# Edge attributes handed over transposed, and one run of 509 columns loaded per group of four edge tiles

**Profiler page.** How to read it: one execution, slowest core, us unless ns; L and a number is a source line. 1 busy time by engine, 2 the same in 40 slices (tenths; PEclk the granted TensorE clock), 3 DMA queues, 4 the chain that set the end, 5 groups by cost and what they waited for, 6 DMA issues and landing times. The chain is left out here.

```text
span 1147.9 us, 21509 instructions
## 1 busy us (share of the span) xinstructions
PE 826.4 (72%) x5377; PEld 673.2 (59%) x5377; DVE 919.5 (80%) x3861; ACT 786.6 (69%) x2095; POOL 767.8 (67%) x810
## 2 busy tenths in 40 slices
PE   3688787878788777877864687776777677667770
PEld 2577776777687767777742355555555455445550
DVE  6778989989989999999876799887778777666650
ACT  2899989989889899999821576654555555555550
POOL 6777766667767676676000777777777777777774
PEclk9999989989989999999975698978887887886665
DMA  5577878888877888888542333432333333232210
GB/s 164 185 265 253 289 250 282 259 275 258 282 252 237 276 264 289 270 291 272 195 147 68 104 121 103 120 94 89 101 101 92 91 101 99 88 87 77 83 53 27
DMA packets 138728, 199.56 MB, mean 174 GB/s; under 512 B 23890, under 2 KB 94679, under 8 KB 138608
## 3 DMA queue, kind: packets, MB, share of 16 engines
q1 hardware_dynamic: 113392, 149.31, 39.6%
q0 software_dynamic: 25216, 48.88, 15.0%
HBM read 110.50 MB, written 90.42 MB: 175 GB/s over the span
## 5 line engine op out<-in xcount | busy, mean ns | idle before, releaser
L632 POOL DMA_INDIRECT x1s<-x_rows,gx x197 | 193.7, 983 | 145.3 <-DVE gx L1414 85.5
L602 POOL DMA_INDIRECT xs<-in_x,gsrc x197 | 187.8, 953 | 103.6 <-issue 50.6
L639 POOL DMA_INDIRECT out_x<-xdst,sidx x197 | 194.6, 988 | 60.0 <-issue 58.8
L608 POOL DMA_INDIRECT xdst<-in_x,gdst x197 | 188.6, 958 | 60.0 <-issue 60.0
L938 ACT ACTIVATE nnorm<-xn,nmr,rstd 128x128 f32<-128x128 f32 x392 | 161.1, 482 | 4.6 <-DVE nmr L1221 4.6
L737 PE MATMUL bank<-src_w,hT 128*128 128x128 f32 x784 | 110.8, 286 | 62.3 <-DVE xn L1262 53.9
L896 PEld LDWEIGHTS bank<-msg,same 128*128 128x128 f32 x394 | 75.2, 226 | 119.2 <-issue 107.5
L737 PEld LDWEIGHTS bank<-src_w,hT 128*128 128x128 f32 x784 | 98.2, 197 | 70.7 <-ACT hT L976 54.2
L896 PE MATMUL bank<-msg,same 128*128 128x128 f32 x394 | 96.3, 332 | 57.1 <-ACT msg L1066 34.2
L976 ACT ACTIVATE hT<-bank 128x512 f32<-128x512 f32 (+1 forms) x198 | 110.4, 580 | 20.6 <-PE bank L691 16.7
L1501 DVE BATCH_NORM_STATS2 stats<-x1s 128x6 f32<-128x128 f32 x197 | 42.9, 279 | 94.4 <-DMA x1s<-x_rows,gx 94.4
(11 more groups left out here) (197 smaller groups left out, 2296.3 us busy)
## 6 DMA issues: line engine op xcount, KB each, us to landing
xn<-in_x SPq DMA_DIRECT2D x49, 512.0 KB
x_rows<-xn SPq DMA_DIRECT2D x49, 512.0 KB
out_x<-xn SPq DMA_DIRECT2D x49, 512.0 KB
edge_attr_transposed<-eaT SPq DMA_DIRECT2D x49, 256.0 KB
drow<-mirrored_dst SPq DMA_DIRECT2D x98, 128.0 KB, 3.4
x_rows<-xdst SPq DMA_DIRECT2D x49, 256.0 KB
eaT<-edge_attr_transposed SPq DMA_DIRECT2D x49, 256.0 KB
eab<-in_edge_attr SPq DMA_DIRECT2D x48, 256.0 KB
```

The source lines that it names most:

```text
L602: pool.indirect_dma_start(xs[:, b, t, :], None, x, bass.IndirectOffsetOnAxis(gsrc[:, k:k + 1], 0)).then_inc(got_src[b], 16)
L608: pool.indirect_dma_start(xdst[:, k, :], None, x, bass.IndirectOffsetOnAxis(gdst[:, k:k + 1], 0)).then_inc(got_dst[b], 16)
L632: pool.indirect_dma_start(x1s[:, r, t, :], None, x1_rows, bass.IndirectOffsetOnAxis(gx1[:, k:k + 1], 0)).then_inc(got_x1[r], 16)
L639: pool.indirect_dma_start(out, bass.IndirectOffsetOnAxis(sidx[:, k:k + 1], 0), xdst[:, k, :], None, bounds_check=N - 1, oob_is_err=False). ...
```

**Old kernel.**

| what | value |
|---|---|
| median of the times | 1151.4 us |
| the profiled execution's own time | 1150.03 us |
| its span in the profile | 1147.9 us |
| TensorE busy (matmul) | 826.4 us (72%) |
| VectorE busy | 919.5 us (80%) |
| ScalarE busy | 786.6 us (69%) |
| GpSimd busy | 767.8 us (67%) |
| VectorE's tenths in 40 slices | 6778989989989999999876799887778777666650 |
| ScalarE's tenths | 2899989989889899999821576654555555555550 |
| TensorE's tenths | 3688787878788777877864687776777677667770 |
| busy share of the DMA engines, tenths | 5577878888877888888542333432333333232210 |

**Task.**

```python
h = relu(layernorm(x))
# layer 0: attention over the edges that end in a node
hw, rh = h @ w.T, edge_attr @ w_r.T
e = leaky_relu(hw[src] @ a0 + hw[dst] @ a1 + rh @ a2)
alpha = softmax of e over the edges with one dst
agg = segment_sum(alpha * (hw[src] + rh), dst)
x = x + relu(where(deg > 0, agg + hw @ loop_w, hw))
# layer 1: filters made from the same edge attributes
h = relu(layernorm(x))
W = ssp(ssp(edge_attr @ w1.T + b1) @ w2.T + b2)     # ssp = softplus - log 2
x = x + segment_sum((h[src] @ fc1_w.T) * W, dst)
```

**Modification.** The host hands over the edge attributes with the features as rows (`ea_t`, 128 x 25000). A group's four tiles cover 4 x 127 = 508 edges, so with the one edge before the group there are 509 columns. They are loaded once for the group in each pass ("half"), with no transpose, no eviction and no copy in DRAM, and tile t reads the columns from t x 127 on, 128 of them. The load into a buffer of the first pass now waits for the last product that reads that buffer.

```diff
+    EC = ET * TE + 1
+    def columns(g):
+        return nt(g) * TE + 1
+    def column_loads(g):
+        return g // 2 + 1 + (g % 2 == 0)
...
-        ea_dram = nc.dram_tensor("edge_attr_transposed", [GE, P, EG], F32, kind="Internal").ap()
...
-        eab = sa("eab", [P, 2, ET, D])
-        eaT = sa("eaT", [P, 2, EG])
+        eaT = sa("eaT", [P, 2, EC])
...
+            def load_columns(tile, g, loaded):
+                last = min(ET * g * TE + columns(g) - 1, E)
+                if g == 0:
+                    sp.dma_start(tile[:, 0, 0:1], ea_t[:, 0:1], allow_slow_non_contiguous=True).then_inc(loaded[0], 16)
+                    sp.dma_start(tile[:, 0, 1:last + 1], ea_t[:, 0:last]).then_inc(loaded[0], 16)
+                else:
+                    first = ET * g * TE - 1
+                    sp.dma_start(tile[:, g % 2, 0:last - first], ea_t[:, first:last]).then_inc(loaded[g % 2], 16)
             def load_edges(g):
-                b, n = g % 2, nt(g)
-                wait(sp, s_tp, turned(g - 2, 2) if g >= 2 else 0)
...
-                    sp.dma_start(eab[:, b, 0:n, :],
-                                 bass.AP(ea.tensor, first * D, [[D, P], [TE * D, n], [1, D]])).then_inc(ea_in[b], 16)
...
+                wait(sp, s_mg, products(g - 2, 3) if g >= 2 else 0)
+                load_columns(eaT, g, ea_in)
...
-            def store_ea(g):
-                if 0 <= g < GE:
-                    sp.wait_ge(s_te, turned(g, 2))
-                    sp.dma_start(ea_dram[g, :, 0:nt(g) * P], eaT[:, g % 2, 0:nt(g) * P]).then_inc(ea_out[g % 2], 16)
...
                 if 2 <= c + 2 < GE:
                     load_edges(c + 2)
-                store_ea(c)
                 store_nodes(c - 1)
...
-                    sp.dma_start(eaT2[:, b, 0:n], ea_dram[g, :, 0:n]).then_inc(et_in[b], 16)
+                    load_columns(eaT2, g, et_in)
...
-            nc.gpsimd.memset(eab[:, :, :, :], 0.0).then_inc(s_zero, 1)
...
-            def turn_ea(g):
-                b, first = g % 2, 16 * (ET - 1 if g % 2 == 0 else 0)
-                pe.wait_ge(ea_in[b], 16 * (g // 2 + 1) + first)
-                turn(g, 2, lambda t: eab[:, b, t, :])
...
-                pe.wait_ge(s_te, turned(g, 1 if r % 2 == 0 else 2))
+                if r % 2 == 0:
+                    pe.wait_ge(s_te, turned(g, 1))
+                else:
+                    pe.wait_ge(s_te, turned(g, 0))
+                    pe.wait_ge(ea_in[g % 2], 16 * column_loads(g))
...
-                        last = pe.matmul(o, eaT[:, g % 2, tile], rel_w[:, :], start=False, stop=True)
+                        last = pe.matmul(o, eaT[:, g % 2, t * TE:t * TE + P], rel_w[:, :], start=False, stop=True)
...
-                        last = pe.matmul(FB2[:, t * D:(t + 1) * D], act1[:, g % 2, t * P:(t + 1) * P], w2_t[:, :],
+                        last = pe.matmul(FB2[:, t * D:(t + 1) * D], act1[:, g % 2, t * TE:t * TE + P], w2_t[:, :],
...
-                if i == 2 and g >= 2:
-                    act.wait_ge(s_mg, products(g - 2, 3))
-                    act.wait_ge(ea_out[g % 2], 16 * (g // 2))
...
-                evict(c, 2)
...
+        if name == "edge_attr_128":
+            a = np.ascontiguousarray(a.T)
```

More of the change, by code:

```diff
@@ L43, in wait, with gnn_kernel @@
         eng.wait_ge(sem, value)
-def gnn_kernel(nc, x, src, dst, ea, w, w_r, att_w, loop_w, fc1_w, w1, b1, w2, b2, out):
+def gnn_kernel(nc, x, src, dst, ea_t, w, w_r, att_w, loop_w, fc1_w, w1, b1, w2, b2, out):
     N = x.shape[0]
@@ L251, in gnn_kernel @@
         h1T = sc("h1T", [P, EG])
-        eaT2 = sc("eaT2", [P, 2, EG])
-        soft1 = sc("soft1", [P, EG])
-        act1 = sc("act1", [P, 2, EG])
+        eaT2 = sc("eaT2", [P, 2, EC])
+        soft1 = sc("soft1", [P, EC])
+        act1 = sc("act1", [P, 2, EC])
         soft2 = sc("soft2", [P, EG])
@@ L282, in gnn_kernel @@
         s_const = sem("constants_made")
-        s_zero = sem("edge_attr_zeroed")
         s_ends = sem("edge_ends_loaded")
@@ L297, in gnn_kernel @@
         ea_in = sems("edge_attr_loaded", 2)
-        ea_out = sems("transposed_edge_attr_stored", 2)
         got_src = sems("src_rows_gathered", XS)
@@ L369, in gnn_kernel @@
             stats_done[c] = n_stats
-            for i in range(5):
-                if (0 <= c < GE) if i < 3 else (c in node_at):
+            for i in (0, 1, 3, 4):
+                if (0 <= c < GE) if i < 2 else (c in node_at):
                     n_turns += 1
@@ L389, in added @@
             return 2 * g + min(2, nt(g))
-        LAST_TURN = turned(GE - 1, 2)
+        LAST_TURN = turned(GE - 1, 1)
         LAST_PRODUCT = products(GE - 1, 1)
@@ L440, in load_nodes @@
                                  x[start:start + NG, :].rearrange("(p t) d -> p (t d)", p=P)).then_inc(x_in[q], 16)
-            def load_edges(g):
-                b, n = g % 2, nt(g)
-                wait(sp, s_tp, turned(g - 2, 2) if g >= 2 else 0)
[L445 to L451, removed]
-                    sp.dma_start(eab[:, b, 0:n, :],
-                                 bass.AP(ea.tensor, first * D, [[D, P], [TE * D, n], [1, D]])).then_inc(ea_in[b], 16)
[L454 to L458, removed]
+            def load_columns(tile, g, loaded):
[6 more added lines that the diff above has]
+                    sp.dma_start(tile[:, g % 2, 0:last - first], ea_t[:, first:last]).then_inc(loaded[g % 2], 16)
+            def load_edges(g):
+                wait(sp, s_mg, products(g - 2, 3) if g >= 2 else 0)
+                load_columns(eaT, g, ea_in)
             load_nodes(0)
@@ L549, in _ @@
                 sp.wait_ge(x1_out[q], STORED[q])
-            for b in range(2):
-                sp.wait_ge(ea_out[b], 16 * len(range(b, GE, 2)))
             sp.wait_ge(s_xo, GE)
@@ L689, in turn @@
                 wait(pe, s_te, u - 2)
-                for t in range(nt(g) if i < 3 else ET):
+                for t in range(nt(g) if i < 2 else ET):
                     last = pe.transpose(TB[(u - 1) % 2][:, t * P:(t + 1) * P], source(t), ident[:, :])
@@ L698, in turn_dst @@
             def turn_dst(g):
-                pe.wait_ge(s_nd, dst_dve(g + 1))
+                wait(pe, s_nd, dst_dve(g + 1))
                 wait(pe, s_nda, dst_act(g + 1))
                 turn(g, 1, lambda t: dnorm[:, t, :])
-            def turn_ea(g):
-                b, first = g % 2, 16 * (ET - 1 if g % 2 == 0 else 0)
-                pe.wait_ge(ea_in[b], 16 * (g // 2 + 1) + first)
-                turn(g, 2, lambda t: eab[:, b, t, :])
             def turn_nodes(c, half):
@@ L828, in _ @@
                     sum_tile(g, 0)
-                if edges:
-                    turn_ea(c)
                 softmax_mid(c)
@@ L872, in first_filter @@
                 if g < GE:
-                    n = nt(g) * P
-                    pe.wait_ge(et_in[g % 2], 16 * (g // 2 + 1))
+                    n = columns(g)
+                    pe.wait_ge(et_in[g % 2], 16 * column_loads(g))
                     wait(pe, s_sp1, g)
@@ L961, in evict @@
             def evict(g, i):
-                if not (0 <= g < GE if i < 3 else g in node_at):
+                if not (0 <= g < GE if i < 2 else g in node_at):
                     return
                 act.wait_ge(s_tp, turned(g, i))
-                n = (nt(g) if i < 3 else ET) * P
+                n = (nt(g) if i < 2 else ET) * P
                 if i == 0 and g:
@@ L969, in evict @@
                     act.wait_ge(s_mg, products(g - 1, 2))
-                if i == 2 and g >= 2:
-                    act.wait_ge(s_mg, products(g - 2, 3))
-                    act.wait_ge(ea_out[g % 2], 16 * (g // 2))
                 if i > 2:
                     wait(act, s_nh, 2 * (node_at[g] - 1) + i - 2)
-                to = eaT[:, g % 2, 0:n] if i == 2 else hT[:, i if i < 2 else i - 1, 0:n]
-                act.activation(to, TB[(turned(g, i) - 1) % 2][:, 0:n], ACT.Copy if i == 2 else ACT.Relu).then_inc(s_te, 1)
+                to = hT[:, i if i < 2 else i - 1, 0:n]
+                act.activation(to, TB[(turned(g, i) - 1) % 2][:, 0:n], ACT.Relu).then_inc(s_te, 1)
             def evict_pair(g, r):
@@ L1051, in softplus @@
                     return
-                n = nt(g) * P
+                n = (columns(g), nt(g) * P)[layer]
                 psum, buf, cap, made, done = ((FB1, soft1, cap_b1, s_w1, s_p1), (FB2, soft2, cap_col, s_w2, s_p2))[layer]
```

**Forecast.** The prediction took VectorE to set the first pass's pace, so the change could only shorten its waits for the other two engines. Sum: 1151.4 - 12 + 3 = 1142.4, predicted 1142 us, range 1129 to 1155.

**Outcome.** Change in run time: +1.0%.

The changed kernel took 1164.09 us (median of 4 runs, 1161.92 to 1168.03), against 1152.83 us for the kernel before in the same comparison. The ratio is 1.010, with a 95% interval of 1.0062 to 1.0138. The prediction said 1142 us, with 1129 to 1155 as its range.

The account below looks back on a forecast made before the run.

Parts of the forecast that it names:

- VectorE sets the pace of the first pass, and its waits for ScalarE and TensorE hold 23.3 us, of which half will go: First pass: VectorE's waits at the Newton step (13.4 us) and node combination (9.9 us) shrink, about 12 us off.
- the 30 us handed back to ScalarE: First pass: removing one 0.60 us PSUM copy in each of 50 steps frees 30 us of ScalarE.
- The later node stores cost 3 us in all: SyncE's queue, first pass: node stores some 2 us later, reload later too, shorter DMA queue gives part back; 3 us added.
- The strongest way to the other side: half a microsecond in each of 50 steps, 25 us against 12, about 1164 us: First pass: later node reloads make VectorE wait about 0.5 us a step, 25 us added; slower by over 0.3%: 0.18.
- The second pass, reading 509 columns instead of 512, counts for nothing: Second pass: loads and waits stay, first load is two transfers in place of one; 0 us counted.

**Why the prediction was wrong.**

The main cause: the edge load's new wait stands at the head of SyncE's queue. It holds the load until the last product of the step, and the node stores behind it go out 3.55 us after their rows are ready instead of 0.85 us (means between 110 and 230 us). Their buffer is reloaded only once they have landed, and with four node buffers that reload closes a loop over two steps, 22.95 us long in the turn that was read. With that one load moved behind the node stores and the reload, and nothing else altered, the kernel took 1139.4 us instead of 1164.1 us. With the wait alone put into the kernel before, it took 1199.6 us instead of 1149.4 us. With the load left at the head and still waiting, but five node buffers instead of four, it took 1141.1 us, so the price is paid through the node reload.

**"VectorE sets the pace of the first pass, and its waits for ScalarE and TensorE hold 23.3 us, of which half will go": near in size, by other waits than named.** With the queue freed, by the moved load or by a third edge buffer, the kernel took 1139.4 and 1139.1 us, 10 us less than the 1149.4 us of before; I had said 12. VectorE's waits for ScalarE's guess and for TensorE's product went from 13.4 + 9.9 = 23.3 us to 7.8 + 6.4 = 14.2 us with the load moved, which is 9.1 us. That match is partly luck. The 23.3 us left out VectorE's wait for TensorE at `side` (5.2 us up to 600 us, 7.7 us up to 610):

```profile
DVE side L1291 <- PE bank L755: 7.7, 4, 2.6
```

Over all rows that wait for TensorE (40 to 610 us) nothing was won: 22.2 us before, 22.6 us with the load moved. What fell were the waits for ScalarE, 14.3 to 8.4 us, and those for transfers, 6.1 to 1.2 us. Of the latter 5.2 us were for node rows, which the prediction did not count among the waits that the change can shorten. I also led up to that number with the 30 us handed back to ScalarE, and ScalarE's own time is not most of it: copies of 0.613 us put back in 47 steps left the kernel at 0.9917 of the time before, against 0.9925 without them. Four transposes put back in each of 47 steps took it to 0.9946. What holds the saving was not settled; the earlier node stores may be part of it.

**"The later node stores cost 3 us in all": this is the step that failed.** I had read that the load moves from 305.52 to behind the product that ends at 307.57, about 2 us, and that the reload had little room, and then wrote down 3 us for all 50 steps because the DMA engines would have less to do. They have less: 0.75 busy instead of 0.82 between 100 and 500 us, and the reload goes out about 1.3 us sooner behind its stores (5.7 us instead of 7.0, mean of 10 and 11 steps between 110 and 230 us). The delay before the stores is larger: in the same steps the store follows its combination by 3.55 us instead of 0.85. The term measured 21 to 25 us, not 3: 24.7 us by the times of the kernels with the load at the head and with it moved (1164.1 and 1139.4), 21 us by their ratios to the kernel before. The mistake was to price a delay inside a loop as if it came once and could be made up. I treated the room of the reload as slack of VectorE, but the reload's lateness moves the next last product, which is what the load waits for.

**"The strongest way to the other side: half a microsecond in each of 50 steps, 25 us against 12, about 1164 us": the mechanism is what happened; the exact figure is partly luck.** VectorE's wait for node rows rose from 5.2 to 21.8 us, in 23 places: 16.6 us and not 25. All its other listed waits together fell, from 38.2 to 27.4 us. VectorE was idle for 13.2 us more in the first pass, and the second pass started 15.1 us later, so part of the loss lies in idle stretches that the list does not hold. I had the mechanism and nearly the price, and gave slower only a chance of 0.18.

**"The second pass, reading 509 columns instead of 512, counts for nothing": right.** It took 517.3 us from its first gather to the end, against 518.4 us.

Why the wait alone costs 50 us in the kernel before and only some 21 to 25 us in the changed one fits the same loop, but no run separates it. The 0.60 us eviction and the four transposes lie between a late reload and the last product, so with the wait in place they are in the loop. So is the store of the transposed attributes, which stands between the edge load and the node stores: with the wait added to the kernel before, these went out 4.7 us after their rows on average (9 steps between 110 and 230 us), against 3.55 us in the changed kernel. The removed work was thus worth 1199.6 - 1164.1 = 35.5 us with the queue blocked (40 us by the ratios 1.045 and 1.010) and 10 us with it free. Part of the price of the wait was hidden by the gain of the rest.

The Trainium skill says on the page "DMA: Bandwidth & Descriptors", section "Anatomy of one DMA — SWDGE (gpsimd) path", that DMA engines do not wait on semaphores, and that any such wait happens on the issuing sequencer before the transfer is dispatched. The trace agrees for SyncE's transfers: the node stores in the changed kernel, whose rows were ready at 129.16, went out at 132.76, 0.37 us after the edge load whose wait stood before them.

**What to carry to other kernels.**

When a transfer gets a later condition, look at what stands behind it in the same issue queue, and follow that to the next instance of the condition: if it comes back there, the delay is paid in every turn of the loop. Here moving one load down the queue, a third buffer for the load, and a fifth buffer for the nodes each gave back all of it (1139.4, 1139.1 and 1141.1 us, against 1164.1). When a buffer comes to be freed by its consumer and no longer by an early copy, give it one more, or issue its load last.

**What was not expected.**

- Nearly 29 us of ScalarE time (47 copies of 0.613 us), put back into the kernel with three edge buffers, cost nothing measurable, though each stood at the place of a real eviction and the engine was then busy for 367.7 of the 400 us between 100 and 500 us. A cost of some 3 us could hide in the intervals.
- The DMA engines moved 13 MB less (199.56 MB before, 186.46 MB after) and their busy share between 100 and 500 us fell from 0.82 to 0.75, and yet the transfers that mattered came later.
- TensorE's granted clock between 100 and 500 us went from 0.97 to 0.93 of 2.4 GHz with the blocked queue, and back to 0.97 when one load was moved. TensorE's idle time before the node products (40 to 580 us) had grown from 50.2 us in 37 places to 74.8 us in 36; with the load moved it was still 65.1 us in 41 places, at the higher clock. So what in the blocked kernel lowered the clock is not settled.
